# Denominators of the queries computed a tile further ahead, first statistics a tile ahead, a fifth slot for loaded tokens

## The chip, the cores and the metric

The kernel runs on the 8 cores of one Trainium2 chip. Every core works on one of the eight sequences (4096 tokens of 1024 features) with the same weights, and the cores exchange nothing. The metric is the device time of the slowest core, in microseconds (us); the time of a kernel is the median of its runs.

## The reference, cut to what matters

```python
x = x + attn(layernorm(x))          # x: 8 x 4096 x 1024
x = x + ffn(layernorm(x))

# attn: linear attention, 16 heads of 64
q = exp(-0.5 * square(xn @ Wq.T));  k = exp(-0.5 * square(xn @ Wk.T));  v = xn @ Wv.T
kv = k.T @ v (per head);  k_sum = sum over tokens of k
out = (q @ kv) / (q . k_sum + 1e-6)
return out @ Wproj.T + bproj

# ffn: blocks of 32 features quantised to FP6 (E2M3 grid) times a scale, for input and weight
out = quantised(x) @ quantised(Wffn).T + bffn
```

## The kernel before, in words

The 4096 tokens of a core are 32 tiles of 128 tokens (NT = 32). The engines run five hand-written programs that meet at semaphores; each engine executes its own program strictly in order. PE is TensorE, DVE VectorE, ACT ScalarE, POOL GpSimd, SP the engine that issues most DMAs.

**First pass, over the tokens.** SP loads tile n of x into one of four slots (`load1`, `xs1`, L296). DVE takes mean and variance (`stats1`, L675 to L684), ACT turns the variance into a reciprocal standard deviation (`rstd1`, L900 and L902), DVE (`norm1`, L692) or, for some tiles, ACT (`scale_ln`, L915) writes the normalised tile in bf16 into a ring of 11 slots. The slot of x is free with that, and SP, which waits for it at L318, issues the tile's transpose by DMA (L320) and the load four tiles on. The first four tiles are transposed on PE instead (`tr_ln`, L401) and copied out by ACT (`evict_ln`, L921). PE multiplies the transposed tile with the key weights in two halves (`k_unit`, L409), ACT squares and exponentiates each half (`k_half`, L927 and L932), and POOL adds up the keys (L1064). Tiles come in six groups (`STARTS` = 0, 4, 10, 16, 22, 27). After the key products of a group PE accumulates its normalised tokens times keys over 16 units (`g_unit`, L421), and DVE (ACT in the first group) adds each unit to a sum in SBUF. DVE runs about five tiles ahead of PE (`AHEAD`). Between the token tiles the FFN weight is quantised in eight slices: SP loads a slice (`wf_load`, L304), DVE quantises it (`quant_w`, L713 to L728) and SP transposes it (L308). The order of SP around tile 7 is: transpose of tile 6, load of tile 10, FFN slice 1; transpose of tile 7, load of tile 11, transpose of FFN slice 0, load of FFN slice 2; transpose of tile 8, load of tile 12. In ACT's program `rstd1(4)` stands between the exponentials of the key halves (1, 0) and (1, 1) (half, tile), and `rstd1(12)` behind those of tile 6. In DVE's, `quant_w(0)`, which needs FFN slice 0, stands ahead of `stats1(4)`.

The first four tiles go through DVE one after another: `stats1(n)`, then `norm1(n)`, which waits for ACT's `rstd1(n)`. PE fills its own waits there with products of the identity that nothing reads (`idle_products`, L522), 18, 8 and 6 of them.

**Between the passes** (225 to 265 us) PE finishes the last group, makes the first four tiles of queries, the sum of the keys, and merges K^T V with the projection weight into one matrix.

**Second pass, a loop over the 32 tiles.** One iteration n of PE is: projection of tile n (`proj`, L499), the two query halves of tile n+4 (`q_half`, L470), FFN of tile n-2 (`ffn`, L514), 16 products each. DVE's iteration is: `residual1(n)` (L826), `quant2(n-1)` (L713 to L728), `normaliser(n+3)` (L781 to L789), `residual2(n-2)` (L833). ACT's is: `norm2(n)` (L956 to L968), then the square and exponential of the two query halves of tile n+4 (`q_exp`, L937 and L941). POOL's is: bias of the FFN onto tile n-1 (L1098), bias of the projection onto tile n+3 (L1094), and the queries of tile n+3 times the reciprocal of their denominator (`normalise_q`, L1102). The denominator comes from DVE's `normaliser`: queries times the sum of the keys (L781), a sum for each head (L785), an addition and a reciprocal, which needs the exponentials of that tile. SP transposes the queries (L341) and the quantised tokens (L366), stores and loads.

What holds PE in the loop: `proj(n)` waits for `residual1(n-1)`, `ffn(n-2)` for the transpose of its quantised tokens and for `residual2(n-3)`, a query half for the square of the half before it in the same bank. All PSUM banks are used.

**The tail.** From tile 28 on the order is written out by hand. DVE's is: `quant2(27)`, `residual1(28)`, `normaliser(30)`, `normaliser(31)`, `residual1(29)`, `quant2(28)`, and on to tile 31, whose quantisation is done in halves (L870 to L883). The quantised tiles 29 to 31 are transposed on PE (`tail_transposes`, L617) and copied by ACT (`evict_last`, L951) before their FFN products (L610, L652). ACT's `norm2(31)` stands behind the copy of tile 29.

## Time and profile before

| | |
|---|---|
| median of 3 runs | 590.33 us (589.9 to 663.55) |
| the profiled execution: its time | 590.61 us |
| its span (first to last instruction, slowest core) | 589.1 us |
| span of the 8 cores | 585.7 to 589.1 us |
| PE busy | 576.0 us (98%) |
| DVE, ACT, POOL busy | 452.4, 318.8, 295.2 us |
| granted clock of PE, all cores | 0.999 to 1.000 |
| DMA moved | 90.01 MB, mean 153 GB/s |

The busy time of PE counts the identity products too. A line of a timeline gives start, duration, engine, source line, operation, output and input; in brackets stands how long the engine was idle before it and what ended that. The view of windows gives, for each stretch, its length and the busy time of each engine with the number of instructions, then the granted clock, the busy share of the DMA engines and what they moved.

### The profile page before, as it was taken

The page shows a single profiled execution, that of the slowest core. Times are in us where ns is not written, and L with a number is a line of the kernel's source. Part 1 is how long each engine was busy: PE and PEld are TensorE (multiplying, and loading weights), DVE is VectorE, ACT ScalarE, POOL GpSimd, SP SyncE. Part 2 cuts the span into 40 slices and gives each one's busy share as a digit, 9 for nine tenths or more (in the row PEclk, how much of TensorE's full clock was granted, in tenths as well). Part 3 has the DMA queues.
Part 4 walks back from the last instruction along what each step waited for, and adds up shares of the span by engine and source line. Part 5 has one row for each costly group of instructions (what it writes and reads, how often), then busy time and mean ns, then how long its engine had stood idle before and what let it go on. Part 6 is the DMA issues. An engine that isn't in the chain of part 4 may idle for free.

```text
span 589.1 us, 9551 instructions; the slowest of 8 cores (585.7 to 589.1 us)
## 1 busy us (share of the span) xinstructions
PE 576.0 (98%) x2752; PEld 263.2 (45%) x2752; DVE 452.4 (77%) x633; ACT 318.8 (54%) x614; POOL 295.2 (50%) x152
## 2 busy tenths in 40 slices
PE   7999899999999999999999999999999999999997
PEld 3444344444444444544444444444444444444443
DVE  4276679479488602767999999999899899999996
ACT  3676636627717254156565555646455464655573
POOL 2050260340530943148575757566575766757783
DMA  8969775756836499865445656575665646566353
GB/s 187 206 136 259 202 208 130 170 131 169 188 93 87 62 147 174 160 193 150 84 144 143 177 140 172 132 163 149 143 180 132 163 139 156 163 144 176 64 155 142
DMA packets 120194, 90.01 MB, mean 153 GB/s; under 512 B 104400, under 2 KB 104656, under 8 KB 119888
## 3 DMA queue, kind: packets, MB, share of 16 engines
q1 hardware_dynamic: 117984, 81.02, 55.5%
q0 software_dynamic: 2160, 8.39, 9.0%
q8 instruction: 23, 0.38, 0.3%
q14 instruction: 27, 0.22, 0.2%
HBM read 55.57 MB, written 16.78 MB: 123 GB/s over the span
## 4 chain that ended last, share of the span: by engine, by line
PE 82%; DMA 6%; DVE 4%; DVEq 2%; SPq 2%; issue 1%; ACTq 1%; ACT 1%; POOL 0%; POOLq 0%
PE mm L470 19%; PE att L499 17%; PE ffp L514 15%; PE att L421 6%; PE ffp L421 6%; PE mm L409 5%; PE mm L421 4%; PE ffp L409 4%; PE att L409 4%; DMA xa<-x 3%; DMA wa<-wk 2%; DMA wq_sb<-wf 1%; ACTq L928 1%; SPq L320 1%; SPq L308 1%
## 5 line engine op out<-in xcount | busy, mean ns | idle before, releaser
L1064 POOL TENSOR_TENSOR kacc<-kacc,ring 128x1024 f32<-128x1024 f32 x30 | 64.4, 2148 | 121.3 <-ACT ring L932 66.9
L1102 POOL TENSOR_TENSOR ring<-ring,zr 128x1024 bf16<-128x1024 bf16 x32 | 60.8, 1901 | 120.7 <-DVE zr L789 120.7
L470 PE MATMUL mm<-wq_sb,lnT 128*128 128x512 bf16 x512 | 116.4, 379 | 0.0
L499 PE MATMUL att<-wa,ring 128*128 128x512 bf16 x496 | 112.1, 379 | 0.1
L514 PE MATMUL ffp<-wd_sb,ring 128*128 128x512 bf16 x464 | 105.0, 379 | 0.0
L1094 POOL TENSOR_TENSOR gt<-gt,ring 128x1024 f32<-128x1024 f32 x32 | 75.4, 2360 | 8.6 <-DMA ring<-bffn 8.6
L1098 POOL TENSOR_TENSOR gt<-gt,ring 128x1024 f32<-128x1024 f32 x32 | 75.6, 2361 | 3.3 <-ACT xa L968 3.2
L470 PEld LDWEIGHTS mm<-wq_sb,lnT 128*128 128x128 bf16 x512 | 50.0, 98 | 60.2
L499 PEld LDWEIGHTS att<-wa,ring 128*128 128x128 bf16 x496 | 48.5, 98 | 58.8 <-issue 0.5
L514 PEld LDWEIGHTS ffp<-wd_sb,ring 128*128 128x128 bf16 x464 | 45.3, 98 | 54.7 <-issue 0.4
L956 ACT ACTIVATE nm<-rsum 128x1 f32<-128x1 f32 x32 | 6.5, 203 | 111.7 <-DVE gt L826 111.7
L941 ACT ACTIVATE ring<-sqb 128x512 bf16<-128x512 f32 x64 | 40.3, 630 | 8.8 <-issue 0.8
L421 PE MATMUL att<-ring 128*128 128x512 bf16 x190 | 44.1, 379 | 0.6 <-ACT ring L932 0.6
L937 ACT ACTIVATE sqb<-mm 128x512 f32<-128x512 f32 x64 | 37.1, 580 | 13.2 <-PE mm L470 13.2
L826 DVE SCALAR_TENSOR_TENSOR gt<-att,gt 128x1024 f32<-128x1024 f32 x31 | 37.9, 1222 | 8.2 <-PE att L499 8.1
L932 ACT ACTIVATE ring<-sqb 128x512 bf16<-128x512 f32 x64 | 40.4, 631 | 5.5
L785 DVE TENSOR_REDUCE tr<-kacc 128x16 f32<-128x1024 f32 x32 | 39.3, 1228 | 4.3
L409 PE MATMUL mm<-wa,lnT 128*128 128x512 bf16 x176 | 40.1, 379 | 1.8 <-DMA lnT<-ring 1.2
L421 PE MATMUL ffp<-ring 128*128 128x512 bf16 x174 | 40.3, 379 | 1.4 <-ACT ring L932 1.4
L781 DVE TENSOR_TENSOR kacc<-ring,kvp 128x1024 f32<-128x1024 bf16 x32 | 39.1, 1221 | 2.9
L968 ACT ACTIVATE xa<-gt,nb,rstd 128x1024 f32<-128x1024 f32 x32 | 39.7, 1241 | 2.2
L409 PE MATMUL att<-wa,lnT 128*128 128x512 bf16 x176 | 39.9, 379 | 0.4 <-ACT lnT L921 0.4
(115 smaller groups left out, 771.9 us busy)
## 6 DMA issues: line engine op xcount, KB each, us to landing
xa<-x SPq DMA_DIRECT2D x32, 512.0 KB, 5.5
gt<-x SPq DMA_DIRECT2D x32, 512.0 KB, 4.4
out<-gt SPq DMA_DIRECT2D x31, 512.0 KB, 3.0
wq_sb<-wf SPq DMA_DIRECT2D x8, 512.0 KB, 5.7
wq_sb<-wq POOLq DMA_DIRECT2D x4, 512.0 KB, 11.9
xa<-wp POOLq DMA_DIRECT2D x4, 512.0 KB, 23.2
wa<-wv POOLq DMA_DIRECT2D x2, 1024.0 KB, 17.9
wa<-wk POOLq DMA_DIRECT2D x3, 512.0 KB, 14.6
```

Source lines behind the costliest of these rows:

```text
L409: m = e.matmul(bank[banks[i]], lnT_tile(c, n), w_half(wa, c, h), start=(c == 0), stop=(c == 7))
L421: m = e.matmul(bank[banks[i]], lns(n)[:, 128 * c:128 * (c + 1)], kts(n)[:, 512 * h:512 * (h + 1)], start=(n == first), stop=(n == end - 1))
L470: m = e.matmul(mm[h], lnT_tile(c, n), w_cols(wq, c, 512 * h), start=(c == 0), stop=(c == 7))
L499: m = e.matmul(pro(n)[:, 512 * g:512 * (g + 1)], qT(n)[:, 128 * c:128 * (c + 1)], w_half(wa, c, g), start=(c == 0), stop=(c == 7))
L514: m = e.matmul(bank[4 + g], xdT(n)[:, 128 * c:128 * (c + 1)], w_cols(wd, c, 512 * g), start=(c == 0), stop=(c == 7))
L932: e.activation(kts(n)[:, 512 * h:512 * (h + 1)], sqs(k), AF.Exp, scale=-0.5).then_inc(kex, 1)
L941: e.activation(qtm(n)[:, 512 * h:512 * (h + 1)], sqs(u), AF.Exp, scale=-0.5).then_inc(qex, 1)
L968: e.activation(l2s(n), xs2(n), AF.Identity, bias=nb[:, q:q + 1], scale=rstd[:, q:q + 1]).then_inc(nr2, 1)
L1064: e.tensor_tensor(ksr[:] if n == NT - 1 else kacc[:], kacc[:], kts(n), ALU.add).then_inc(kac, 1)
L1094: e.tensor_tensor(xs2(n), xs2(n), bp_bc, ALU.add).then_inc(xb, 1)
L1098: e.tensor_tensor(xs2(n), xs2(n), bf_bc, ALU.add).then_inc(xf, 1)
L1102: e.tensor_tensor(heads(qtm(n)), heads(qtm(n)), zs(n).broadcast_to([128, 16, 64]), ALU.mult).then_inc(qzd, 1)
```

## The change

Four things are changed.

1. **A fifth slot for x in the first pass.** Tile n goes to slot n % 5; the fifth slot is a part of the buffer `wq_sb` that the first pass did not use. The loads then run five tiles ahead of the normalisation instead of four: `load1(4)` is issued behind FFN slice 0 and `load1(n + 5)` behind the transpose of tile n. Small buffers and the semaphores of loads and transposes get five places. Before the query weights are loaded over the slot, POOL waits for the transposes of five tiles instead of four.
2. **The first four tiles.** DVE and ACT take the statistics of tile n+1 before tile n is normalised and copied. PE's identity products are 25, 7 and 3 instead of 18, 8 and 6, and its products of tiles 0 to 3 come in another order: the transposes of tile 3 stand before the products of tile 2, and tile 3 is treated as tile 2 is.
3. **The second pass from tile 8.** At n = 8 DVE computes the denominators of tiles 11 and 12, and from then on those of tile n+4, until tile 30 in iteration 26. In the same iterations (8 to 26) ACT does the exponentials of tile n+4 before `norm2(n)`.
4. **The tail.** `normaliser(30)` is no longer there; `normaliser(31)` stands behind `residual1(28)`. DVE quantises tile 28 as it quantised tile 29: block maxima, then the residual of the next tile, then the rest. PE does three products of the second FFN half of tile 28 ahead of the transposes of tile 29, and two of tile 30's ahead of the first transposes of tile 31. No product is added or left out but the three identity products.

The diff, cut to its core (left out: the small buffers' sizes, `q = n % 5` in the helpers, the semaphore counts):

```diff
     def xs1(n):
-        return xa[:, (n % 4) * D:(n % 4 + 1) * D]
+        return wq[:].bitcast(F32)[:, 3 * D:4 * D] if n % 5 == 4 else xa[:, (n % 5) * D:(n % 5 + 1) * D]
...
         e.wait_ge(wk_s[3], 16)
         wf_load(0)
+        load1(4)
         for n in range(NT):
             e.wait_ge(nrm, n + 1)
             if n >= FIRST:
-                e.dma_start_transpose(out=chunks(lnt(n)), in_=lns(n)).then_inc(ltr[n % 4], 16)
-            if n + 4 < NT:
-                load1(n + 4)
+                e.dma_start_transpose(out=chunks(lnt(n)), in_=lns(n)).then_inc(ltr[n % 5], 16)
+            if n + 5 < NT:
+                load1(n + 5)
...
-        idle_products(18)
+        idle_products(25)
         tr_ln(0)
-        idle_products(8)
+        idle_products(7)
         tr_ln(1)
-        idle_products(6)
+        idle_products(3)
...
-        e.wait_ge(tev, 3)
-        k_unit(0, 2, range(4))
         tr_ln(3)
+        for n in range(2, 4):
+            e.wait_ge(tev, n + 1)
+            k_unit(0, n, range(4))
         e.wait_ge(wk_s[2], 16)
-        for n in range(3):
+        for n in range(4):
             k_unit(0, n, range(4, 8))
-        e.wait_ge(tev, 4)
-        k_unit(0, 3)
...
         ffn(NT - 4, 0)
+        ffn_half(NT - 4, 1, range(3))
...
         tail_transposes(o, range(8))
-        ffn(NT - 4, 1)
+        ffn_half(NT - 4, 1, range(3, 8))
...
         ffn_half(p, 0, range(4, 8))
+        ffn_half(p, 1, range(2))
         e.wait_ge(xqh, 1)
         tail_transposes(q, range(4))
-        ffn_half(p, 1, range(8))
+        ffn_half(p, 1, range(2, 8))
...
-        for n in range(FIRST):
-            stats1(n)
-            norm1(n)
+        stats1(0)
+        stats1(1)
+        norm1(0)
+        stats1(2)
+        norm1(1)
+        stats1(3)
+        norm1(2)
+        norm1(3)
...
-            if n < NT - 5:
+
+            if n <= 8:
                 normaliser(n + 3)
+            if 8 <= n < NT - 5:
+                normaliser(n + 4)
             if 2 <= n < NT - 5:
                 residual2(n - 2)
         quant2(NT - 5)
         residual1(NT - 4)
-        normaliser(NT - 2)
         normaliser(NT - 1)
-        residual1(NT - 3)
         t = tr[:, 0:192].bitcast(F32)
-        quant2(NT - 4)
-
-        n = NT - 3
-        e.wait_ge(nr2, n + 1)
-        block_max(l2s(n), t)
-        residual1(NT - 2)
-        to_fp8(l2s(n), t, t[:, 32:64])
-        e.wait_ge(xtr[(n - 2) % 3], 16 * ((n - 2) // 3 + 1))
-        scaled(xds(n), xq, t[:, 32:64])
+
+        for n in range(NT - 4, NT - 2):
+            e.wait_ge(nr2, n + 1)
+            block_max(l2s(n), t)
+            residual1(n + 1)
+            to_fp8(l2s(n), t, t[:, 32:64])
+            e.wait_ge(xtr[(n - 2) % 3], 16 * ((n - 2) // 3 + 1))
+            scaled(xds(n), xq, t[:, 32:64])
...
-        for n in range(FIRST):
-            rstd1(n)
-            evict_ln(n)
+        rstd1(0)
+        rstd1(1)
+        evict_ln(0)
+        rstd1(2)
+        evict_ln(1)
+        rstd1(3)
+        evict_ln(2)
+        evict_ln(3)
...
-            norm2(n)
+            if not 8 <= n < NT - 5:
+                norm2(n)
             if n + 4 < NT:
                 q_exp(2 * n + 8)
                 q_exp(2 * n + 9)
+            if 8 <= n < NT - 5:
+                norm2(n)
```

## Rows read from the trace of the kernel before

**Rows 1.** The page's head: span of the profiled execution.

```profile
span 589.1 us, 9551 instructions; the slowest of 8 cores (585.7 to 589.1 us)
```

**Rows 2.** View of windows: stretch, length, busy time of each engine, clock, DMA.

```profile
38.00:72.00 34.00, 30.76 (x142) 13.82 (x142) 21.09 (x35) 22.71 (x52) 6.54 (x4) 1.00 0.94 208
72.00:224.00 152.00, 152.00 (x706) 68.88 (x704) 98.29 (x156) 79.45 (x155) 59.63 (x35) 1.00 0.69 142
...
265.00:568.30 303.30, 303.30 (x1407) 137.40 (x1404) 273.56 (x356) 170.87 (x329) 201.27 (x93) 1.00 0.57 145
568.30:589.10 20.80, 16.11 (x97) 8.04 (x96) 15.62 (x21) 10.29 (x19) 9.43 (x4) 1.00 0.42 162
```

**Rows 3.** Timeline of 33 to 70 us, the rows in which waits end.

```profile
33.98 0.29 ACT L900 ACTIVATE lv<-mv,eps 128x1 f32<-128x1 f32 x1 [1.16 <-DVE mv L684]
...
38.74 1.24 PE L421 MATMUL att<-ring 128*128 128x512 bf16 x5 [0.63 <-ACT ring L932]
...
60.15 3.61 PE L409 MATMUL mm<-wa,lnT 128*128 128x512 bf16 x16 [1.18 <-DMA lnT<-ring]
...
61.37 0.69 DVE L681 BATCH_NORM_STATS2 bn<-xa 128x6 f32<-128x512 f32 x1 [3.88 <-DMA xa<-x]
...
63.03 0.29 ACT L900 ACTIVATE lv<-mv,eps 128x1 f32<-128x1 f32 x1 [3.28 <-DVE mv L684]
...
69.73 1.67 PE L421 MATMUL ffp<-ring 128*128 128x512 bf16 x7 [1.43 <-ACT ring L932]
```

**Rows 4.** DMA issues of 44.8 to 55.5 us: KB each, us from issue to landing.

```profile
wq_sb<-wf SPq DMA_DIRECT2D x1, 512.0 KB, 7.7
...
xa<-x SPq DMA_DIRECT2D x1, 512.0 KB, 7.1
lnT<-ring SPq DMA_TRANSPOSE x1, 6.9
...
xa<-x SPq DMA_DIRECT2D x1, 512.0 KB, 6.3
```

**Rows 5.** Timeline of SP's queue, 46 to 53 us.

```profile
46.72 1.22 SPq L320 DMA_TRANSPOSE lnT<-ring  x1
...
48.79 3.76 SPq L308 DMA_TRANSPOSE wd_sb<-wq_sb  x1
```

**Rows 6.** The first loads of x (L314, tiles 1 to 3), and DVE's first normalisation.

```profile
DMA to landing us min/median/max: 6.1/9.1/9.9
...
7.03 0.94 DVE L692 TENSOR_SCALAR ring<-xa,mv,rstd 128x1024 bf16<-128x1024 f32 x1 [0.84 <-ACT rstd L902]
```

**Rows 7.** Timeline of one iteration of the second pass, 395 to 410 us.

```profile
395.90 1.23 DVE L826 SCALAR_TENSOR_TENSOR gt<-att,gt 128x1024 f32<-128x1024 f32 x1 [0.27 <-PE att L499]
...
399.87 1.24 ACT L968 ACTIVATE xa<-gt,nb,rstd 128x1024 f32<-128x1024 f32 x1
...
401.68 1.22 DVE L781 TENSOR_TENSOR kacc<-ring,kvp 128x1024 f32<-128x1024 bf16 x1
...
402.26 0.58 ACT L937 ACTIVATE sqb<-mm 128x512 f32<-128x512 f32 x1
...
402.98 0.63 ACT L941 ACTIVATE ring<-sqb 128x512 bf16<-128x512 f32 x1
...
404.78 1.22 DVE L833 TENSOR_TENSOR gt<-ffp,gt 128x1024 f32<-128x1024 f32 x1
...
409.45 3.62 PE L514 MATMUL ffp<-wd_sb,ring 128*128 128x512 bf16 x16
```

**Rows 8.** Timeline of the tail, 555 to 578 us.

```profile
555.90 1.22 DVE L781 TENSOR_TENSOR kacc<-ring,kvp 128x1024 f32<-128x1024 bf16 x1
...
570.78 0.61 PE L617 MATMUL kvp<-ident,xa 128*128 128x128 bf16 x8 [0.46 <-DVE xa L728]
...
576.37 1.23 DVE L870 TENSOR_REDUCE tr<-xa 128x32 f32<-128x1024 f32 x1
...
577.82 1.89 PE L610 MATMUL mm<-wd_sb,ring 128*128 128x512 bf16 x8 [0.19 <-ACT ring L951]
```

More of the change, by code:

```diff
@@ L68, in build_nc @@
     bn6 = sbt("bn6", [128, 24], F32)
-    mv = sbt("mv", [128, 4 * 2], F32)
-    nm = sbt("nm", [128, 4], F32)
+    mv = sbt("mv", [128, 5 * 2], F32)
+    nm = sbt("nm", [128, 5], F32)
     rsum = sbt("rsum", [128, 4], F32)
     ssq = sbt("ssq", [128, 4], F32)
-    lv = sbt("lv", [128, 4], F32)
-    rstd = sbt("rstd", [128, 4], F32)
-    nb = sbt("nb", [128, 4], F32)
+    lv = sbt("lv", [128, 5], F32)
+    rstd = sbt("rstd", [128, 5], F32)
+    nb = sbt("nb", [128, 5], F32)
     small = sbt("small", [128, 96], F32)
@@ L107, in build_nc @@
     iot = sem("iot")
-    xld = [sem("xld%d" % i) for i in range(4)]
+    xld = [sem("xld%d" % i) for i in range(5)]
     xlp = [sem("xlp%d" % i) for i in range(1, FIRST)]
@@ L121, in build_nc @@
     tev = sem("tev")
-    ltr = [sem("ltr%d" % i) for i in range(4)]
+    ltr = [sem("ltr%d" % i) for i in range(5)]
     kmm = sem("kmm")
@@ L173, in x1_loaded @@
     def x1_loaded(n):
-        return 16 * sum(not 1 <= m < FIRST for m in range(n % 4, n + 1, 4))
+        return 16 * sum(not 1 <= m < FIRST for m in range(n % 5, n + 1, 5))
     def x2_loaded(n):
@@ L188, in ln_moved @@
     def ln_moved(n):
-        return 16 * (n // 4 - FIRST // 4 + 1)
+        return 16 * len(range(n, FIRST - 1, -5))
     def group_of(n):
@@ L295, in load1 @@
         def load1(n):
-            e.dma_start(out=xs1(n), in_=x_d[128 * n:128 * (n + 1), :]).then_inc(xld[n % 4], 16)
+            e.dma_start(out=xs1(n), in_=x_d[128 * n:128 * (n + 1), :]).then_inc(xld[n % 5], 16)
         def load2(n):
@@ L562, in tensor_program @@
             for n in range(STARTS[g], STARTS[g + 1]):
-                e.wait_ge(ltr[n % 4], ln_moved(n))
+                e.wait_ge(ltr[n % 5], ln_moved(n))
                 k_unit(0, n)
@@ L675, in stats1 @@
         def stats1(n):
-            q = n % 4
+            q = n % 5
             if 1 <= n < FIRST:
@@ L679, in stats1 @@
             else:
-                e.wait_ge(xld[q], x1_loaded(n))
+                e.wait_ge(xld[n % 5], x1_loaded(n))
             e.bn_stats(bns(n, 0), xs1(n)[:, 0:512])
@@ L686, in norm1 @@
         def norm1(n):
-            q = n % 4
+            q = n % 5
             e.wait_ge(rst, n + 1)
@@ L897, in rstd1 @@
         def rstd1(n):
-            q = n % 4
+            q = n % 5
             e.wait_ge(st1, n + 1)
@@ L905, in scale_ln @@
         def scale_ln(n):
-            q = n % 4
+            q = n % 5
             e.drain()
@@ L1078, in gpsimd_program @@
                 e.wait_ge(wtr[1], 64)
-                for m in range(NT - 4, NT):
-                    e.wait_ge(ltr[m % 4], ln_moved(m))
+                for m in range(NT - 5, NT):
+                    e.wait_ge(ltr[m % 5], ln_moved(m))
                 for i in range(4):
```

## The prediction

> **What bounds the kernel now.** I read the windows first, because one number decides how much a change of order can bring: how long PE is not busy. The span is 589.1 us [rows 1]. In 72 to 224 us and in 265 to 568.3 us PE has no idle time at all [rows 2]; 1407 products in 303.3 us are 0.2156 us each, 3.45 us for sixteen. A change that takes no product away can gain nothing there. It can only fill what is idle: 34.00 - 30.76 = 3.24 us in 38 to 72 us, and 20.80 - 16.11 = 4.69 us in the tail [rows 2]. The second number holds the last additions and the last store behind the last product (about 3.2 us, which no edit touches), so some 1.5 us of it lie between products.
>
> The timeline then says what the 3.24 us are: three waits of PE, 0.63 us at 38.74 for ACT's key exponentials, 1.18 us at 60.15 for the transpose of tile 8, 1.43 us at 69.73 for ACT's exponentials again [rows 3]. For each I go back to what is late. At 69.73: ACT stood still for 3.28 us until 63.03, in `rstd1(12)`, because the statistics of tile 12 began only at 61.37, after 3.88 us of waiting for the load of its x [rows 3]. The exponentials behind that are late by these 3.28 us. At 38.74: ACT took `rstd1(4)` at 33.98 after 1.16 us of waiting for DVE, whose `stats1(4)` stands behind the quantisation of FFN slice 0, and so behind a DMA. Between that and PE's wait ACT has work without a pause.
>
> **The fifth slot.** It moves each load one tile of normalisation earlier; every tile issues the same transpose and the same load as before. In SP's order tile 12 takes the place that tile 11 had. That load was issued at 47.98, right behind the transpose issued at 46.72 [rows 5], and took 7.1 us [rows 4], so it was there at 55.1 us. The load of tile 12 landed at 61.3, where the statistics begin [rows 3]; it took 6.3 us [rows 4]. So x of tile 12 comes about 6 us earlier, its statistics (1.6 us) are ready at about 57, and ACT wants them at 63.03 - 3.28 = 59.75. The wait of 3.28 us is gone, ACT's exponentials come 3.28 us earlier, and PE's wait of 1.43 us ends with them. Gain: 1.43 us. It is not given back later, since from 72 us on everything follows PE: DVE's additions, the weight loads, all are released by counts of PE's units.
>
> The wait at 60.15 is another matter. The transpose of tile 8 was issued behind FFN slice 0's, whose issue alone held SP for 3.76 us [rows 5], and which came behind the transpose of tile 7. With the fifth slot tile 7 is normalised some 3 us earlier (x of tile 8 no longer keeps DVE), but SP is still busy with the issue of FFN slice 1 until 45.3, so it can save 46.72 - 45.3 = 1.4 us at most. Would the data come earlier too? FFN slice 1, issued at 44.87, took 7.7 us and landed at 52.6; the transpose behind it took 6.9 us and landed at 53.6; the load behind that at 55.1 [rows 4, 5]. They land in the order of issue, about 1 to 1.5 us apart, in a stretch whose DMA share is 0.94 [rows 2]. What stands behind FFN slice 1 waits for its turn, and the slice is issued when it was. And the 3.76 us of issue end at 52.55, about when the transpose before it lands: SP itself is held by the data. I take nothing for this wait, with 0 and 1.18 us as its bounds. The Trainium skill ("DMA: Bandwidth & Descriptors", section on queues, rings and completion order) says that on each DMA engine descriptors are consumed in ring order; by that rule the transpose keeps its place and the wait stays, while by a fixed 6.9 us from issue it would shrink to nothing.
>
> The wait at 38.74 stays: `load1(4)` is issued when it was, FFN slice 0 too, and `stats1(4)` stands behind the same quantisation. One more load (tile 8) follows in the queue behind tile 7, when DVE has nothing due from it. Gain 0, bound 0.63.
>
> **The first four tiles.** x of tiles 1, 2 and 3 lands 6.1, 9.1 and 9.9 us after its issue [rows 6], that is at 7.6, 11.1 and 12.4. Before, `norm1(0)` ran at 7.03 [rows 6]; now `stats1(1)` stands in front of it and waits until 7.6, so `norm1(0)` runs at about 9.3. Likewise `norm1(1)` waits behind `stats1(2)`, from 11.1 to 12.7, and comes 1.9 us later than before, `norm1(2)` about 1 us later, `norm1(3)` 1.5 us earlier. The 25 identity products cover the first. The first key products come up to 1 us later, those of tile 3 no longer wait for two round trips, and I find PE at the first key-value unit 0 to 0.3 us later than before. This is not on the path that sets the end: ACT has 1.16 us and PE 0.63 us to spare before the chain that starts with `rstd1(4)` at 33.98 [rows 3]. Cost 0. If x lands later than here, the loss is direct, up to 1.6 us (one `stats1`), of which 0.63 is hidden.
>
> **The second pass.** PE has no idle time here, so the question is only whether the edit makes some. DVE has 0.27 us to spare in an iteration of 10.36 us [rows 7]. The work of an iteration is the same, except at n = 8, which has two denominators. One costs 404.78 - 401.68 = 3.10 us [rows 7]. DVE is then 3.10 us late and makes up 0.27 us in each iteration, so that it is late for eleven. What is late next: `residual2`, which ended at 404.78 + 1.22 = 406.00, ends at 409.10; PE wants it at 409.45 [rows 7]. 0.35 us are left, so no stall. This is the tightest place; each 0.1 us beyond costs PE 0.1 us, once. The transposes of the quantised tiles have over 4 us before and keep more than 1.
>
> From n = 8 the denominator needs exponentials made in the same iteration. The second query half of tile n+4 ends where the FFN products begin, at 409.45 - 10.36 = 399.09. Square and exponential take 402.98 + 0.63 - 402.26 = 1.35 us, and start some 0.25 us behind the products: ready at 400.7. DVE comes to the denominator at 401.68 [rows 7]: 1.0 us to spare. In return `norm2(n)` waits for ACT. It ran from the end of the residual, 397.13, to 401.11, 4.0 us; now it ends at 404.7, and DVE asks for it at 406.26 + 1.23 = 407.5: 2.8 us to spare. POOL's bias for tile n waits for `norm2(n)` too, and starts about where it starts now, behind the queries; the queries of the next tile are simply ready earlier. Cost and gain 0.
>
> **The tail.** One denominator (3.1 to 3.3 us of DVE) is gone from it: `normaliser(31)` now takes the place of `normaliser(30)`, and the one at 555.90 [rows 8] falls away. But PE works through until 568.3 [rows 2], so what DVE gains before that is not PE's. Behind it, tile 30's quantised tokens come about 0.9 us earlier. PE's waits of 0.46 us at 570.78 and 0.19 us at 577.82 [rows 8] are filled or shortened; three products are done ahead of the first. But the last tile is governed by another chain: transposes of tile 29, ACT's copy, `norm2(31)`, DVE at 576.37 [rows 8], and that copy starts as before, since the three products fill the 0.46 us. So the last tile's quantisation moves by 0.1 us, and PE, which comes 0.5 us earlier to the last transposes, meets it there. Gain 0.5 us, bounds 0 and 1.5 (all idle time between these products).
>
> **The sum.** 590.61 - 1.43 - 0.5 = 588.7 for the profiled execution, which lies 0.28 us over the median of the runs (590.33). So 588.4 us.
>
> **The rivals.**
> *The wait for tile 8 goes too.* If the DMAs take a fixed time from issue, the transpose of tile 8 comes up to 1.4 us earlier and 1.18 us more are gained: 587.2. For it: its landing was on PE's path by 1.18 us only. Against: the landings in order of issue.
> *It doesn't do what it says.* The load of tile 12 lands only about 60 us because the queue is full, and the first tiles lose more than their cover, which gives back the rest: 590.3. For it: latencies of 6 to 8 us [rows 4]. Against: tile 12 needs to gain only 3.3 of its 6 us.
> *Slower: the denominator waits for ACT.* If from n = 8 the exponentials are ready later than DVE asks, DVE waits in each of 19 iterations. The wait is free up to 0.27 us; the exponentials would have to be 1.0 + 0.27 us later than worked out, and each 0.1 us over that costs 1.9 us. It decides from 1.4 us: at 1.5 us the time is 588.4 + 4.4 = 592.8. Against it: ACT has nothing ahead of the square but the exponential of the other half, long done.
>
> **How the numbers follow.** Forecast 0.58 (own range 587.6 to 589.3); tile 8 too, 0.17; no effect 0.15; slower 0.10, of which 0.02 so much that it passes 2%. The low end is all gains at once: 590.33 - 1.43 - 1.18 - 1.5 = 586.2. The high end, 591.2, takes in no effect and a head 1 us late, and leaves out most of the slower case. 2% is 11.8 us, about what a measurement of this kernel can tell from no change. A gain of that size is excluded, since PE has only about 8 us of idle time in the parts touched: faster 0.01, same 0.96, slower 0.03.
>
> **What would show it.** PE's idle time in 38 to 72 us falls from 3.24 to about 1.8 us; the wait of ACT for the statistics of tile 12 is gone, and the wait of PE for ACT's exponentials at the start of the second group with it; a wait of about 1 us for the transpose of tile 8 is still there. In the second pass PE stays at 100%, and DVE's waits for the projection vanish for about eleven iterations from n = 8 on. The tail behind the last projection takes 20.3 us instead of 20.8. I would be wrong if PE waits for `residual2` at n = 8 or 9, if DVE waits for ACT's exponentials, or if the first key-value unit comes more than 0.6 us later.

## The result, and the profile after

| | before | after |
|---|---|---|
| median of 26 runs each, us | 590.75 (589.71 to 663.55) | 588.36 (587.84 to 592.86) |
| ratio of the times | | 0.9961, 95% interval 0.9953 to 0.997 |
| profiled execution, us | 590.61 | 588.56 |
| its slowest core and its span, us | core 3, 589.1 | core 7, 587.0 |

The kernel is 0.4% faster, less than the 2% that count as a change, but the whole interval lies below 1. In some executions of either kernel four cores, or all eight, show a lower granted clock and the time is some per cent longer (663.55 us is taken as one); such executions are left out of all ratios, and for the first four kernels below, where cores 4 to 7 ran at 0.93 to 0.97 every time, only cores 0 to 3 are compared.

To compare one core with another it helps to cut the span at marks that every core has: the first key product of tile 4, that of tile 10, the first output projection, and that of tile 31. Means over the eight cores of the profiled execution, with the lowest and highest in brackets, read from the timeline of PE:

| stage, us | before | after |
|---|---|---|
| start to tile 4 | 45.24 (44.0 to 46.2) | 44.82 (43.5 to 46.4) |
| tile 4 to tile 10 | 42.45 (41.44 to 44.37) | 41.44 (41.44 on all eight) |
| tile 10 to first projection | 175.04 | 175.00 |
| first projection to tile 31's | 300.44 | 300.54 |
| tile 31's projection to the end | 24.39 (24.2 to 24.6) | 23.87 (23.7 to 24.2) |

From tile 4 to tile 10, 41.44 us is the time without a wait. The mean core gains 1.9 us: 1.0 from tile 4 to 10, 0.5 in the tail, 0.4 ahead of tile 4, less 0.1 in the loop. Before, PE waited at the start of the second group on six of the eight cores (0.39 to 1.43 us), and for the transpose of tile 8 on core 3 alone; so of the 1.0 us some 0.8 is the group's wait and 0.2 the other. Each of these waits costs some 0.16 us more than its bracket says.

The first row spreads by more than two microseconds over the cores of one execution, in both kernels, and no other row does now; so it decides which core is slowest. From core 3 of before to core 7 of after it is 1.36 us longer (44.99 to 46.35), tile 4 to 10 is 2.93 us shorter (44.37 to 41.44), the tail 0.54 us shorter (24.21 to 23.67), the loop 0.08 us longer: about -2.1, which is the difference of the spans.

The windows of the kernel after, core 7, same columns and nearly the same stretches as [rows 2]:

```profile
38.00:72.00 34.00, 32.71 (x151) 14.63 (x151) 23.29 (x39) 26.79 (x60) 9.32 (x5) 1.00 1.09 248
...
265.00:566.90 301.90, 301.90 (x1400) 136.74 (x1399) 272.57 (x354) 173.38 (x329) 203.00 (x93) 1.00 0.56 148
566.90:587.00 20.10, 15.74 (x97) 7.90 (x94) 14.58 (x20) 9.28 (x16) 7.06 (x3) 0.98 0.34 131
```

PE's idle time in 38 to 72 us is 1.29 us instead of 3.24, none in the loop, and the stretch behind the last projection is 20.10 us instead of 20.80. The timeline shows the waits that answer to [rows 3]:

```profile
28.84 1.22 DVE L715 TENSOR_REDUCE small<-wq_sb 128x32 f32<-128x1024 f32 x1 [12.23 <-DMA wq_sb<-wf]
...
35.33 0.29 ACT L907 ACTIVATE lv<-mv,eps 128x1 f32<-128x1 f32 x1 [2.27 <-DVE mv L686]
...
40.09 1.24 PE L422 MATMUL att<-ring 128*128 128x512 bf16 x5 [1.28 <-ACT ring L939]
...
55.76 0.69 DVE L683 BATCH_NORM_STATS2 bn<-xa 128x6 f32<-128x512 f32 x1 [0.69 <-DMA xa<-x]
...
58.18 0.28 ACT L907 ACTIVATE lv<-mv,eps 128x1 f32<-128x1 f32 x1
...
60.16 3.62 PE L410 MATMUL mm<-wa,lnT 128*128 128x512 bf16 x16
...
67.07 2.75 PE L422 MATMUL ffp<-ring 128*128 128x512 bf16 x12
69.66 2.75 PE L422 MATMUL mm<-ring 128*128 128x512 bf16 x12
```

The statistics of tile 12 start at 55.76 instead of 61.37 and ACT takes them at 58.18 without a wait; the second group's products run on at 69.66. The products of tile 8 at 60.16 follow those before them without a gap: this wait is gone too, which the prediction had kept. What is left is one wait, 1.28 us at 40.09, and its chain begins with FFN slice 0, which DVE takes up as it lands, at 28.84: quantisation, statistics of tile 4, `rstd1(4)` 2.27 us late. In the second pass DVE's residuals show how it makes up the second denominator:

```profile
342.62 1.21 DVE L833 SCALAR_TENSOR_TENSOR gt<-att,gt 128x1024 f32<-128x1024 f32 x1
355.88 1.21 DVE L833 SCALAR_TENSOR_TENSOR gt<-att,gt 128x1024 f32<-128x1024 f32 x1
365.88 1.21 DVE L833 SCALAR_TENSOR_TENSOR gt<-att,gt 128x1024 f32<-128x1024 f32 x1
```

They follow one another after 13.26 us, then after 10.0 us eight times, until a wait for the projection appears again at 446.16. And the tail, answering to [rows 8]:

```profile
574.73 1.23 DVE L877 TENSOR_REDUCE tr<-xa 128x32 f32<-128x1024 f32 x1 [1.00 <-ACT xa L975]
...
578.41 0.38 PE L617 MATMUL kvp<-ident,xa 128*128 128x128 bf16 x4 [0.77 <-DVE xa L890]
```

The last tile's quantisation begins at 574.73, 1.64 us earlier on the clock but 12.27 us ahead of the end of the span; before, at 576.37, it was 12.73 us ahead. PE waits 0.77 us at the last transposes, where before it waited 0.35: the end is now set by that quantisation. Counted from the projection of tile 31, the last transposes come only 0.11 us earlier, and the rest of the 0.54 us is that PE has two products fewer to do behind them (0.43 us).

### The profile page after: what moved, and what is told of

Same layout as the page of the kernel before. It is cut to its first block, busy times and chain, and to the rows that moved or that the text cites. A ratio compares the mean times of both kernels' runs of the same rounds, so it can differ in the third digit from the quotient of the medians.

```text
span 587.0 us, 9558 instructions; the slowest of 8 cores (584.5 to 587.0 us)
## 1 busy us (share of the span) xinstructions
PE 575.9 (98%) x2755; PEld 263.4 (45%) x2755; DVE 451.8 (77%) x633; ACT 322.2 (55%) x614; POOL 294.8 (50%) x152
## 4 chain that ended last, share of the span: by engine, by line
PE 91%; DMA 4%; DVE 2%; ACT 1%; issue 1%; ACTq 1%; DVEq 0%; POOL 0%; SPq 0%; POOLq 0%
PE mm L471 19%; PE att L500 18%; PE ffp L515 17%; PE att L422 7%; PE ffp L422 6%; PE mm L410 6%; PE att L410 5%; PE ffp L410 5%; PE mm L422 5%; DMA wa<-wk 2%; DMA wq_sb<-wf 1%; DMA xa<-x 1%; PE mm L500 1%; ACTq L935 0%; PE ffp L654 0%
## 5 line engine op out<-in xcount | busy, mean ns | idle before, releaser
L515 PE MATMUL ffp<-wd_sb,ring 128*128 128x512 bf16 x456 | 103.1, 379 | 0.0
L515 PEld LDWEIGHTS ffp<-wd_sb,ring 128*128 128x128 bf16 x456 | 44.5, 98 | 54.0 <-issue 0.4
L725 DVE TENSOR_TENSOR y<-xa,tr 128x1024 fp8e4<-128x1024 f32 x31 | 37.9, 1222 | 2.3
```

The lines of the kernel that those rows point to most:

```text
L515: m = e.matmul(bank[4 + g], xdT(n)[:, 128 * c:128 * (c + 1)], w_cols(wd, c, 512 * g), start=(c == 0), stop=(c == 7))
```

## The experiments

Four kernels do one part of the change alone, one repeats the whole, three move DMAs around tile 8 and tile 4, and four change the order in the second pass or at the start of the first. A ratio is always to the kernel before on the same chip. For the first four the mean span of cores 0 to 3 is given, with a 95% interval; for the kernel before it was 586.67 ± 0.24 us beside them, in 11 runs.

**The fifth slot alone.**

```diff
-        return xa[:, (n % 4) * D:(n % 4 + 1) * D]
+        return wq[:].bitcast(F32)[:, 3 * D:4 * D] if n % 5 == 4 else xa[:, (n % 5) * D:(n % 5 + 1) * D]
```

(with the loads five tiles ahead, as in the change)

> The kernel before with the fifth slot for x alone (loads five tiles ahead; first four tiles, second pass and tail as before). Theory A, the slot brings what was gained in the first pass: ACT no longer waits for the statistics of tile 12, and from the first product of tile 4 to that of tile 10 PE needs 41.4 us on every core, as in the kernel after, where before it was 41.4 to 44.4 us (42.5 in the mean of the cores). Time 1.0 to 2.5 us below before on the slowest core, ratio about 0.997; tail unchanged (24.2 to 24.7 us from the projection of tile 31). Rival R, the first-pass gain needs the new order of the first four tiles: the stretch from tile 4 to tile 10 keeps 42 us and more on several cores, and the time is within 0.5 us of before.

Measured: mean span 586.15 ± 0.33, 0.5 us less. The wait at the start of the second group is absent on all four cores. By itself this says little, as it was also absent on eight of the twelve cores 0 to 3 of the next three kernels, which lack the slot. Over all kernels it is clear: in the profiled executions none of 76 cores with the slot has this wait (over 0.1 us), and 10 of 20 without it have it (cores 4 to 7 of the first four kernels left out). Tile 4 to tile 10 takes 43.46, 42.70, 41.44 and 41.44 us: on cores 0 and 1 the wait for tile 8's transpose is there, on cores 2 and 3 it is not. The timeline of core 0:

```profile
43.96 1.29 SPq L321 DMA_TRANSPOSE lnT<-ring  x1
...
46.42 5.09 SPq L308 DMA_TRANSPOSE wd_sb<-wq_sb  x1
...
52.23 1.85 SPq L321 DMA_TRANSPOSE lnT<-ring  x1
...
60.50 3.61 PE L410 MATMUL mm<-wa,lnT 128*128 128x512 bf16 x16 [1.87 <-DMA lnT<-ring]
```

Tile 7's transpose is issued at 43.96, earlier than the 46.72 of [rows 5], and yet tile 8's comes only at 52.23, since the issue of FFN slice 0's held SP for 5.09 us. It then took 8.03 us to land, on core 1 8.13, on cores 2 and 3 6.76 and 5.31. In 40 to 60 us the DMAs of cores 0 and 1 moved 230 and 237 GB/s, those of cores 2 and 3 274 and 293. So with the slot alone the wait goes with what the core's DMAs get done, and neither "stays" nor "goes" is the rule; my theory of 41.4 us on every core failed on two.

**The first four tiles alone.**

```diff
+        stats1(0)
+        stats1(1)
+        norm1(0)
+        stats1(2)
+        norm1(1)
+        stats1(3)
+        norm1(2)
+        norm1(3)
```

(with ACT's and PE's part of it)

> The kernel before with the new order of the first four tiles alone (statistics one tile ahead, identity products 25, 7 and 3). Theory A, its gain and loss are hidden behind ACT's wait for the statistics of tile 4, which hang on the load of FFN slice 0: PE's first product of tile 4 starts as before on cores where PE waits for ACT at about 38 us, and at most 0.5 us earlier on the others; the time is within 0.5 us of before, ratio 0.999 to 1.001. Rival R, the order costs: PE starts tile 4 later by up to 1.4 us, as on the slowest core of the kernel after (46.35 against 44.99 us), and the time rises by about 1 us. Rival G, it is the part that gains: 1 us or more below before.

Measured: mean span 585.85 ± 0.17, 0.8 us less than before. In its profile tile 4 starts at 45.87, 43.18, 45.38 and 43.67, a mean of 44.5 against 45.0 on the same cores of [rows 1]'s execution, well inside the spread of either. Tile 4 to 10 takes 41.44 us on three of them and 41.76 on the other, almost without a wait, though nothing of this edit lies there and the fifth slot is missing. The tail is unchanged (24.4). So the waits of this stage come and go with the landings of DMAs, and how much of the 0.8 us is the edit stays open. One thing goes with this edit in all kernels, though: on cores 0 to 3 tile 8's transpose lands 4.8 us after its issue here (mean), and 4.9 to 5.6 us in the seven other kernels with the new order in which it still stands behind FFN slice 0's; without the new order it is 5.9 to 7.1 us, with the slot alone 7.1. Why, no run shows.

**The second pass and the tail alone.**

```diff
-            norm2(n)
+            if not 8 <= n < NT - 5:
+                norm2(n)
...
-        normaliser(NT - 2)
         normaliser(NT - 1)
```

(with the rest of parts 3 and 4)

> The kernel before with the second pass and the tail alone (denominators four tiles ahead from tile 8, exponentials before the second norm, the tail's new order). Theory A: nothing in the loop, where PE stays without idle time; from the projection of tile 31 to the end 23.7 us instead of 24.3, so 0.5 us below before, ratio 0.999. In the loop the residual of tile 9 starts 13.3 us after that of tile 8, and the next eight follow at 10.0 us. Rival R: the loop costs something that the gain of the first pass hid; then the time is at or above before.

Measured: mean span 585.87 ± 0.35. The loop takes 300.53 us, the tail 23.9 instead of 24.4, both as in the whole change. On core 2 the second group's wait of 1.33 us is still there. The tail's gain comes from this part alone. Of the 0.8 us of mean span the tail and the loop explain some 0.35; the rest is inside the intervals.

**PE's order in the tail alone.**

```diff
         ffn(NT - 4, 0)
+        ffn_half(NT - 4, 1, range(3))
...
+        ffn_half(p, 1, range(2))
         e.wait_ge(xqh, 1)
```

> The kernel before with PE's order of the tail alone: three products of tile 28's second FFN half ahead of the transposes of tile 29, two of tile 30's ahead of the first transposes of tile 31; DVE and ACT as before. Theory A, the tail gains because DVE delivers tile 30 about 0.9 us earlier: without that PE fills its wait of 0.46 us at the transposes of tile 29, but waits longer for tile 30's, and the gain is 0 to 0.2 us, ratio 1.000. Rival R, PE's order is what gains: the tail takes 23.7 us from the projection of tile 31, and the time is 0.5 us lower.

Measured: mean span 586.61 ± 0.22, no difference; the tail on cores 0 to 3 is 23.99, 24.39, 24.00 and 24.36, a mean of 24.2, 0.2 us less than before. So of the 0.5 us some 0.2 is PE's order and 0.3 the denominator and the order of DVE's quantisation.

**The whole change once more**, on the chip of the next three, to have them beside it.

> The kernel after once more, on the chip of the three runs beside it, as their base. Both theories: 0.996 to 0.997 of before on cores with a full clock; 41.4 us from the first product of tile 4 to that of tile 10, the loop and the tail as in its first profile; PE's wait at about 38 us for ACT's exponentials, which hang on the statistics of tile 4, on some of the cores.

588.05 us (587.66 to 588.65), ratio 0.9951 (0.9936 to 0.9965). Tile 4 to 10: 41.44 us on all eight cores. From the landing of tile 4's transpose to that of tile 8's it is 16.3 us as the mean of the cores, 17.5 in the profiled execution of above, and 18.6 in that of before.

**FFN slice 1 three tiles earlier.**

```diff
-            if n == 6:
+            if n == 3:
                 wf_load(1)
```

> The kernel after with the load of FFN slice 1 issued behind the load of tile 8 (at about 26 us) instead of behind that of tile 11, so that it is out of the queue when the transposes of tiles 7 and 8 are issued. Theory Q, the transposes wait their turn behind what the queue still has to move: tile 7's transpose lands about 1.3 us earlier after its issue (6 us or less instead of 7 to 8), and tile 8's 1 to 2 us earlier against tile 4's. Theory L, a transpose takes its time from its own issue whatever stands in front: both latencies stay as in the base run. The time is that of the base within 0.5 us by both, since PE seldom waits there any more.

588.36 us, ratio 0.9957 (0.9942 to 0.9972): no difference from the whole change beside it. But tile 7's transpose now lands 6.2 us after its issue (mean of the cores; 7.2 with the slice in front), and tile 8's comes 15.6 us behind tile 4's instead of 16.3. The slice in front costs the transpose 1.0 us. No core waits for it either way.

**x of tile 4 ahead of FFN slice 0**, and its statistics ahead of the quantisation.

```diff
-        wf_load(0)
         load1(4)
+        wf_load(0)
...
-        quant_w(0)
         stats1(4)
+        quant_w(0)
         stats1(5)
```

> The kernel after with the load of tile 4 ahead of that of FFN slice 0, and in DVE's program the statistics of tile 4 ahead of the quantisation of slice 0. Theory A, PE's wait at about 38 us comes from ACT's wait for these statistics, and they hang on the slice: ACT's wait of 1 to 2 us at about 34 us and PE's of up to 1.3 us are gone on all cores, the first product of tile 4 comes at 43.5 to 45.1 us, and the slowest core is 0.5 to 1.2 us faster than the base. Rival R, PE is held by something else as well (the exponentials themselves, the transpose of tile 4, later that of tile 8 because slice 0 is quantised later): the time stays within 0.3 us of the base, and the wait reappears at tile 8.

590.1 us (12 runs), ratio 0.9983 (0.9966 to 0.9999): the gain is mostly lost. The rival named the place: the waits for tile 8 are back on cores 1 and 5 (0.95 and 0.54 us), and the wait near 38 us is still there on cores 0, 5 and 7 (0.45 to 0.50 us). Tile 4 starts at 43.52 to 46.62 us, no earlier than in the change. The two latest starts, 45.89 and 46.62, are those of cores 1 and 3, where the granted clock fell to its lower level (0.50, 1.2 GHz) near 12 and 14 us; more on this below. The profiled execution (589.23 us) is below the median, so these waits do not account for the whole 2 us.

**The same, with slice 0's transpose and slice 2's load behind tile 9.**

```diff
-                    if n == (NT - 1 if j == 7 else STARTS[g] + AHEAD + 2):
+                    if n == (NT - 1 if j == 7 else 9 if j == 0 else STARTS[g] + AHEAD + 2):
```

> The run e8_x4first, and the transpose of FFN slice 0 with the load of slice 2 issued behind the load of tile 14 instead of behind that of tile 12, so that SP is not held by them when tile 8 is normalised. Theory A: the transpose of tile 8 is issued 4 to 5 us earlier and lands 2 to 3 us earlier against tile 4's; no core waits at tile 8; the time is that of e8 where that wait was absent, and up to 1 us lower where it had appeared. Rival R, the data are the limit and not SP: tile 8's transpose lands less than 1 us earlier.

588.67 us, ratio 0.996 (0.9945 to 0.9975), no difference from the whole change beside it that is clear of the intervals. Tile 8's transpose now lands 14.5 us behind tile 4's, 2.5 us earlier than in the kernel just above (17.0), and no core waits for it. That is the larger lever on this wait: the issue of the FFN slice's transpose, which holds SP (the load of slice 2 moved with it). The wait near 38 us is there on four cores; the timeline of core 3 says why:

```profile
31.70 1.22 DVE L715 TENSOR_REDUCE small<-wq_sb 128x32 f32<-128x1024 f32 x1 [2.90 <-DMA wq_sb<-wf]
...
38.46 0.29 ACT L907 ACTIVATE lv<-mv,eps 128x1 f32<-128x1 f32 x1 [1.91 <-DVE mv L686]
...
40.37 1.24 PE L422 MATMUL att<-ring 128*128 128x512 bf16 x5 [1.38 <-ACT ring L939]
```

DVE waits 2.90 us for slice 0, which lands 3.0 us later than in the whole change (mean of the cores), and the statistics of tile 5 stand behind it: the wait went from `rstd1(4)` to `rstd1(5)`.

**The statistics of tiles 4 and 5 both ahead of the quantisation**, x loaded behind slice 0 as in the change, slice 1 early and slice 0's transpose late.

```diff
-        quant_w(0)
         stats1(4)
         stats1(5)
+        quant_w(0)
```

> The changed kernel with both statistics of tiles 4 and 5 ahead of the quantisation of the FFN weight's first slice, that slice's transpose and the load of slice 2 behind tile 9 instead of behind tile 8's, and slice 1's load behind tile 3 instead of 6. Theory: the wait of TensorE at 38 to 41 us (0.2 to 1.3 us on half of the cores of the changed kernel) is ScalarE late with an eviction because it waits for the statistics of tile 4 or 5 behind the quantisation; here neither stands behind it, so the wait is gone on all eight cores; the start of tile 4's products then varies over the cores by the first loads alone. Landing of tile 8's transpose minus that of tile 4's: 14 to 15.5 us (17.6 in the changed kernel). Time 0.2 to 0.6 us under the changed kernel's, about 588.0. Rival (the lost time at the head is that of the late first loads, the wait only shows where it was spent): the wait's place empties and the start of tile 4 comes no earlier, 588.4. Other rival: statistics of tile 6 or norm1 of tile 4 now stand behind the quantisation, and the wait moves once more, to 41 to 43 us.

This and the next three ran on a third chip, where the changed kernel did not run and the kernel before took 589.78 us; against the change, only stages and ratios are compared.

593.1 us, ratio 1.0048 (1.003 to 1.0066): slower than before. Tile 8's transpose is earlier than hoped (12.5 us behind tile 4's), but tile 4 itself starts 2.6 us later than in the change (mean 47.46 us) and PE waits up to 3.6 us. The timeline of core 3, and its window of 46.4 to 50 us:

```profile
34.79 8.26 POOL L1079 TENSOR_TENSOR kacc<-kacc,ring 128x1024 f32<-128x1024 f32 x3 [0.69 <-ACT ring L939]
34.84 3.16 DVE L725 TENSOR_TENSOR y<-wq_sb,small 128x1024 fp8e4<-128x1024 f32 x1
38.07 2.99 DVE L730 TENSOR_TENSOR wq_sb<-y,small 128x1024 bf16<-128x1024 fp8e4 x1
40.99 2.61 DVE L694 TENSOR_SCALAR ring<-wq_sb,mv,rstd 128x1024 bf16<-128x1024 f32 x1
...
45.17 0.29 ACT L907 ACTIVATE lv<-mv,eps 128x1 f32<-128x1 f32 x1 [6.77 <-DVE mv L686]
...
46.36 3.57 PE L422 MATMUL att<-ring 128*128 128x512 bf16 x8 [3.62 <-ACT gt L953]
49.73 4.62 PE L410 MATMUL ffp<-wa,lnT 128*128 128x512 bf16 x16
...
46.40:50.00 3.60, 3.60 (x9) 1.24 (x10) 3.45 (x8) 2.56 (x7) 0.00 (x0) 0.50 0.78 202
```

The wait moved a third time, to `rstd1(6)`, and grew: the quantisation now lies beside POOL's first additions, and three of DVE's operations take 3.16, 2.99 and 2.61 us, where the same lines take 1.23, 1.23 and 0.81 us in the kernel after. That is 5.5 us, of which PE sees 3.6. And PE pays twice: behind its wait of 3.62 us the granted clock is 0.50, the lower of its two levels, so that the next eight products take 3.57 us instead of 1.89 and the sixteen of tile 4 4.62 instead of 3.62, 2.7 us more. It fell so on three of the four cores that waited 3.6 us, this one among them.

**The second denominator at iteration 2.**

```diff
-            if n <= 8:
+            if n <= 2:
                 normaliser(n + 3)
-            if 8 <= n < NT - 5:
+            if 2 <= n < NT - 5:
                 normaliser(n + 4)
```

(ACT's order likewise)

> The changed kernel, with the second denominator and the exchange of order on ScalarE at iteration 2 of the second pass instead of 8. Theory (the lateness of VectorE adds up): at the pass's start VectorE's residuals are already late (they follow one another 10.0 us apart, an iteration takes 10.36 us, and they catch up only after several iterations), by about 2.1 us at iteration 1 in the records; 2.1 + 3.1 for the added denominator = 5.2 us, more than the 3.45 us that the quantised rows have to spare before TensorE asks for them. So TensorE waits once, about 1.8 us, near 300 us, the loop from the first output projection to the 27th is about 302.3 us long and not 300.5, and the time is 1.5 to 2 us over the changed kernel's, 589.5 to 590.5. Rival (the place doesn't matter, the buffers take it up): loop 300.5 us, no wait of TensorE, the changed kernel's time within 0.5 us.

589.85 us, ratio 1.0 (0.9987 to 1.0013). The loop takes 302.36 us on all eight cores, with one wait of PE (core 0):

```profile
293.76 1.22 DVE L840 TENSOR_TENSOR gt<-ffp,gt 128x1024 f32<-128x1024 f32 x1
...
295.13 2.10 PE L515 MATMUL ffp<-wd_sb,ring 128*128 128x512 bf16 x9 [1.76 <-DVE gt L840]
```

The forecast was 302.3 us and one wait of 1.8 us. The rival, that the place doesn't matter, is out: the loop takes 1.8 us longer on every core. At iteration 2 DVE is still late from the start of the pass, and the denominator comes on top.

**The second denominator at iteration 24**: the same edit with 24.

> The changed kernel with the second denominator and the exchange of order at iteration 24 instead of 8: the same work is taken out of the tail, but VectorE gets only three iterations to make up the 3.1 us. Theory: it makes up 0.36 us an iteration, so it comes into the tail about 2.0 us late, and the tail (last iteration's first product to the end) keeps only a part of the 0.56 us gained: 24.0 to 24.3 us against 23.9 as the mean of the cores in the changed kernel and 24.4 in the one before. Time 588.5 to 588.8. Rival (in the tail VectorE waits anyway, so the lateness is lost in its waits): tail 23.9 and the changed kernel's time.

589.25 us, ratio 0.9993 (0.9982 to 1.0004). The tail is 23.86 us as in the change, against my theory; but the loop is 301.9 us, and the loss is there (core 0):

```profile
542.76 1.22 DVE L730 TENSOR_TENSOR xa<-y,tr 128x1024 bf16<-128x1024 fp8e4 x1
...
544.07 1.24 SPq L367 DMA_TRANSPOSE ring<-xa  x1
...
547.61 3.61 PE L515 MATMUL ffp<-wd_sb,ring 128*128 128x512 bf16 x16 [1.23 <-DMA ring<-xa]
```

At tile 28 the query products end, PE's iteration is 3.45 us shorter, and the quantised tokens have to be there that much sooner. Their transpose is issued at 544.07 and lands 3.54 us later. On core 0 of the kernel after it is issued at 542.95 for products that start at 547.27, 4.32 us ahead, so 0.78 us are to spare there. DVE about 2.0 us late costs 2.0 - 0.78 = 1.2 us. The lateness was sized rightly, its place was not. Counted from the first product of tile 4, the transpose is issued 2.08 us later than in the kernel after.

**ACT's old order with denominators four tiles ahead.**

```diff
-            if not 8 <= n < NT - 5:
-                norm2(n)
+            norm2(n)
             if n + 4 < NT:
                 q_exp(2 * n + 8)
                 q_exp(2 * n + 9)
-            if 8 <= n < NT - 5:
-                norm2(n)
```

> The changed kernel with its denominators four tiles ahead, but ScalarE's statistics and root of a row (norm2) ahead of the exponentials in every iteration, as they stand in the kernel before. Theory (the recorded slower rival, with its condition forced): the denominator on VectorE then waits for exponentials that ScalarE begins only when it has done norm2 of the row that VectorE gave it just before; the cycle residual, norm2 (3.2 us), exponentials of the tile (some 4 us), denominator (3.1 us) closes within one iteration and no longer fits in 10.36 us. Period about 12.3 us in 19 iterations, so about 37 us more: 625 us, with TensorE waiting about 2 us in each iteration. Rival (the exchange of order was not needed, since the exponentials of a tile that far ahead may be taken from the iteration before): loop 300.5 us and 588.4 us.

623.46 us, ratio 1.057 (1.0547 to 1.0593). One iteration on core 0:

```profile
403.97 0.20 ACT L963 ACTIVATE nm<-rsum 128x1 f32<-128x1 f32 x1 [5.71 <-DVE gt L833]
...
409.71 0.63 ACT L948 ACTIVATE ring<-sqb 128x512 bf16<-128x512 f32 x1
410.50 1.22 DVE L788 TENSOR_TENSOR kacc<-ring,kvp 128x1024 f32<-128x1024 bf16 x1 [2.17 <-ACT ring L948]
...
414.96 1.24 PE L515 MATMUL ffp<-wd_sb,ring 128*128 128x512 bf16 x5 [1.56 <-DVE gt L840]
```

PE's products of the FFN follow one another 12.08 us apart instead of 10.36. In the kernel after, the waits of DVE in the loop have no line for ACT's exponentials at all; here they come to 40.3 us in 18 waits (core 0). With two runs the interval is wide, but the loss is far outside it.

## Why the prediction came out as it did

**The fifth slot, tile 12: right.** It said that x of tile 12 lands about 6 us earlier and the wait of 3.28 us with PE's 1.43 behind it goes. The statistics begin 5.6 us earlier, and the wait at the second group is absent on every core of every kernel that has the slot.

**The wait for tile 8: wrong.** The step that failed is "I take nothing for this wait". Its argument was that SP is held by the data, so that the transpose can't be issued earlier, and it took the time from issue to landing as unchanged. As means of the eight cores:

| us | before | after |
|---|---|---|
| FFN slice 1 issued, landed | 43.7, 50.9 | 43.2, 50.8 |
| tile 7's transpose issued, landed | 45.3, 51.9 | 43.9, 51.7 |
| tile 8's transpose issued, landed | 51.6, 58.3 | 51.4, 56.7 |

The first half of the argument holds: tile 7's transpose is issued 1.4 us earlier and lands when it did, and tile 8's is issued when it was. The Trainium skill ("DMA: Bandwidth & Descriptors", section "Queues, rings and completion order") has descriptors consumed in ring order on each DMA engine; these means agree with it, as the transpose lands 1 us behind the slice in both. With the slice taken away from in front it lands only 1.0 us sooner after its issue, so the slice alone does not set the time. What failed is the other half: tile 8's transpose lands 5.3 us after its issue instead of 6.8. On the slowest cores it is the same: issued at 53.99 on core 7 of after, 0.7 us later than on core 3 of before, it lands after 4.85 us instead of 6.65. The rival with a fixed time from issue is no better, since tile 7's took 7.8 us instead of 6.6 and tile 8's 5.3 instead of 6.8. Nor is one core a guide: on core 3 of after tile 7's transpose, issued 1.8 us earlier, did keep its 6.9 us. Why tile 8's became quicker stays open; it goes with the new order of the first four tiles, not with the slot. The low bound of the range had this step at 1.18 us, and that is what the profiled core gained. On seven of eight cores of the kernel before there was no such wait at all: it was a feature of the slowest core, and the view of one core had not said so.

**The first four tiles: cost 0 right, two of its steps wrong.** PE was to reach the first key-value unit 0 to 0.3 us later; it comes 0.7 us earlier in the mean (25.5 to 24.9). And "the 25 identity products cover the first" fails: on seven of eight cores PE waits for the first normalised tile, up to 2.00 us, where before it was at most 0.82. On core 1, where it waited longest, the clock fell (timeline, and the window of 13 to 15 us):

```profile
11.26 0.61 PE L402 MATMUL tr<-ident,ring 128*128 128x128 bf16 x8 [2.00 <-DVE ring L694]
...
13.98 1.06 PE L402 MATMUL kvp<-ident,ring 128*128 128x128 bf16 x8
...
13.00:15.00 2.00, 2.00 (x12) 1.31 (x11) 1.93 (x5) 0.37 (x2) 0.00 (x0) 0.50 1.02 126
```

In 13 to 15 us the granted clock is 0.50, the eight transposes of 13.98 take 1.06 us instead of 0.61, and this core's first key-value unit is the latest of the eight (26.07). Before, core 1 reached it at 25.03, so one of the recorded signs of being wrong, "more than 0.6 us later", is met on this core. This is a price of part 2 that the prediction doesn't have: a core whose mean clock over its span is 0.997 or less occurs 33 times in 216 with the change (27 executions, the profiled one among them) and 4 times in 32 with the first four tiles alone, but 8 times in 420 in the kernels with the old order (before, slot alone, second pass alone, PE's tail alone). In 15 of the 27 executions it is the slowest core.

The start of tile 4 mostly hides it, since that is set elsewhere. On seven of the eight cores of after, and five of before, tile 4 starts 17.6 us behind the landing of FFN slice 0; on the others it starts 19.3 (before: 19.0) us behind the first key-value unit. The slice is loaded when the key weights have landed, and POOL loads these when x of tile 0 has. So the recorded condition, "if x lands later than here, the loss is direct", was met on core 7 of after, but by another path than the statistics: x of tile 0 was 1.3 us later than on core 3 of before, the slice 1.36 us, and tile 4 started 1.36 us later, though the first key-value unit was 0.1 us earlier (25.11 and 25.21). Of the 0.4 us that the mean core gains here, 0.3 is the landing of the slice, which no edit touches, and 0.1 the new order.

**So the total was right by luck in part.** Predicted were 588.4 with -1.43 and -0.5. Between the slowest cores it was -2.93 from tile 4 to 10 (1.43 for the group, 1.18 for tile 8, 0.32 that these two waits cost beyond their brackets), +1.36 ahead of tile 4, -0.54 and +0.08: two misses that offset each other. A third piece of luck is the base: the median of before over 26 runs is 590.75 us, not the 590.33 from which the sum starts, so the change brought 2.4 us and not 1.9.

**The loop: right, its sizes off.** DVE makes up 10.36 - 10.0 = 0.36 us in an iteration and is late for nine, not 0.27 and eleven. The 0.27 us of [rows 7] was its wait for PE in that iteration and not all that it can make up; where DVE runs without a wait, at the start of the pass of the kernel before, its residuals already follow one another 10.0 us apart (283.91, 293.91, 303.91). "0.35 us are left" at `residual2` measured 0.14: it starts at 354.75, takes 1.22 us, and PE's products that need it start at 356.11. No core stalls in the loop. The runs that move the extra denominator to iteration 2 or 24 stall once, for 1.8 and 1.2 us.

**The slower rival:** it named the right mechanism (the denominator waits for ACT). With ACT's order exchanged it did not come up; without the exchange the kernel is 5.7% slower than the one before. "1.0 us to spare" was sized rightly: once DVE has caught up, the exponentials of core 7 are done 0.96 us before the denominator begins.

```profile
471.06 0.63 ACT L948 ACTIVATE ring<-sqb 128x512 bf16<-128x512 f32 x1
...
472.65 1.22 DVE L788 TENSOR_TENSOR kacc<-ring,kvp 128x1024 f32<-128x1024 bf16 x1
```

**The tail: right.** -0.54 us against -0.5, and by the path that was described: the last tile's quantisation moves by 0.1 us, and the last transposes meet it, with a wait of 0.77 us. It is the second pass's part that brings it, PE's order 0.2 of it.

## What to carry to other kernels

Before a wait of one core is priced, look for it on all cores: if only the slowest has it, its removal is worth the distance to the next core, and the stretch with the widest spread over the cores decides the result. An operation taken earlier on a full engine is paid for with lateness that decays slowly, so put it where the lateness is zero at the start and again zero before the pattern gets shorter; here iterations 2 and 24 both lost what iteration 8 keeps. A wait on an in-order queue that is dodged by one exchange turns up at the next element: three orders around FFN slice 0 moved it from tile 4's statistics to tile 5's and tile 6's. And look at the granted clock wherever an edit lets PE stand for a while: with part 2 of the change, and with both statistics ahead of the quantisation, products ran at half speed behind the wait.

## What the runs showed of the hardware that was not expected

- Operations of DVE beside additions of POOL can take two to three times as long: 3.16, 2.99 and 2.61 us instead of 1.23, 1.23 and 0.81. The second and third do so on all eight cores of that kernel; the first does so (2.43 to 3.16 us) where it starts behind POOL's addition, and takes 1.23 us on core 0, where it starts at 35.76 and the addition at 35.91. POOL's three additions take 8.26 us in all there; its additions of this line have a median of 2.13 us elsewhere. It looks as if each waited for the other's operation to end, but that is not settled: in the second pass of the kernel before (core 3) 27 of DVE's multiplications L723 run beside POOL's additions L1094, and all take 1.22 us, POOL's 2.35 to 2.38. No run separated the two kinds.
- SP's issue of the transpose of FFN slice 0, with a transpose of a tile in flight ahead of it, took 2.9 to 4.1 us on the eight cores of before and of after and up to 5.09 us with the slot alone, against 1.2 to 1.4 us for nine in ten of all transposes; whatever stands behind it in SP's program starts later by that. With FFN slice 1 out of the way it was 1.9 to 3.0 us.
- The transpose of tile 7 took between 5.85 us (core 5 of before) and 9.10 us (core 7 of after) from issue to landing; the start of tile 4 spreads by 2 to 3 us over the cores of one execution, though all do the same work.
- The granted clock of PE fell to 0.50 on cores where PE had stood for 2.00 us until 11.26 us and for 3.62 us until 46.36 us; other cores with waits of 2.10 us and 3.62 us at these places kept 1.00.
